# Second layer's feed-forward of a four-layer decoder as one block, two token chunks in the two halves of the partitions

**Trace summary.** How to read it: one execution, slowest core, us unless ns; L and a number is a source line. 1 busy time by engine, 2 the same in 40 slices (tenths; PEclk the granted TensorE clock), 3 DMA queues, 4 the chain that set the end, 5 groups by cost and what they waited for, 6 DMA issues and landing times. The chain is left out here.

```text
span 2859.0 us, 45328 instructions
## 1 busy us (share of the span) xinstructions
PE 2439.3 (85%) x17844; PEld 1843.0 (64%) x17844; DVE 1516.2 (53%) x1963; ACT 1088.7 (38%) x1925; POOL 471.3 (16%) x335
## 2 busy tenths in 40 slices
PE   5899889698887888698798859999789989699995
PEld 3666667575776554464445538999666666489993
DVE  3555548395674871581796862222367768501114
ACT  2566546242332443473102631211156656233331
POOL 1223210111001000110101011222134410122221
PEclk7999999697787998798899978999889999689996
DMA  7999910130000000210000044666400000545552
GB/s 213 323 326 331 302 55 2 38 110 21 1 0 17 1 5 12 75 70 11 8 0 12 1 169 159 218 218 217 162 33 2 2 16 2 196 139 182 184 169 94
DMA packets 201374, 292.74 MB, mean 102 GB/s; under 512 B 14520, under 2 KB 180432, under 8 KB 187472
## 3 DMA queue, kind: packets, MB, share of 16 engines
q1 hardware_dynamic: 193696, 269.57, 28.8%
q0 software_dynamic: 7488, 20.46, 2.2%
HBM read 218.69 MB, written 71.30 MB: 101 GB/s over the span
## 5 line engine op out<-in xcount | busy, mean ns | idle before, releaser
L2322 PE MATMUL psum<-L_ffn_tile_in,L_ffn_first 128*128 128x128 f32 x2964 | 347.6, 277 | 0.0
L2322 PEld LDWEIGHTS psum<-L_ffn_tile_in,L_ffn_first 128*128 128x128 f32 x2964 | 341.2, 194 | 0.1
L2360 PE MATMUL psum<-L_ffn_second,L_ffn_places 128*128 x1092 | 248.8, 379 | 1.2 <-DVE L_ffn_tile_out L2646 0.7
L2360 PEld LDWEIGHTS psum<-L_ffn_second,L_ffn_places 128*128 128x128 f32 x1092 | 201.5, 190 | 26.1 <-issue 2.0
L623 ACT COPY L_xattn_probsT<-psum 77x512 f32<-77x512 f32 x256 | 135.6, 577 | 83.6 <-PE psum L502 83.6
L2464 ACT ACTIVATE L_ffn_places<-psum,L_ffn_first 128x128 f32<-128x128 f32 x312 | 88.9, 368 | 189.6 <-PE psum L2322 189.6
L502 PE MATMUL psum<-identity,L_xattn_probs 128*77 128x128 f32 x1024 | 140.7, 282 | 15.0 <-ACT L_xattn_probsT L623 14.9
L2646 DVE TENSOR_SCALAR L_ffn_tile_out<-psum,L_ffn_slot 128x256 f32<-128x256 f32 x39 | 18.9, 484 | 248.6 <-PE psum L2360 248.6
L2284 POOL DMA_INDIRECT L_ffn_out_rows<-L_ffn_tile_out,L_ffn_put_at x78 | 77.0, 987 | 438.6 <-ACT L_ffn_tile_out L2471 226.0
L502 PEld LDWEIGHTS psum<-identity,L_xattn_probs 128*77 128x77 f32 x1024 | 117.0, 150 | 35.0 <-ACT L_xattn_probs L616 18.5
L2621 DVE TENSOR_SCALAR L_ffn_rows_in<-L_ffn_rows_in,L_ffn_slot 128x256 f32<-128x256 f32 x39 | 13.8, 355 | 212.7 <-DMA L_ffn_rows_in<-L_ffn_token_rows,L_ffn_take_at 212.6
(11 more groups left out here) (409 smaller groups left out, 5109.4 us busy)
## 6 DMA issues: line engine op xcount, KB each, us to landing
L_ffn_first<-in_L_ffn_first SPq DMA_DIRECT2D x39, 1408.0 KB, 6.1
L_ffn_first<-in_L_ffn_first SPq DMA_DIRECT2D x39, 1028.0 KB, 5.0
rel_scores<-L_attn_by_distance SPq DMA_DIRECT2D x16, 1024.0 KB, 9.6
L_attn_scores<-rel_scores SPq DMA_DIRECT2D x16, 1024.0 KB, 7.6
rel_probs<-L_attn_probs SPq DMA_DIRECT2D x16, 1024.0 KB, 8.8
L_attn_probs_by_distance<-rel_probs SPq DMA_DIRECT2D x16, 1024.0 KB, 7.5
L_ffn_gates<-L_ffn_gate_dram SPq DMA_DIRECT2D x16, 1024.0 KB, 4.8
rel_scores<-L_attn_by_distance SPq DMA_DIRECT2D x16, 512.0 KB, 8.6
```

The source lines that it names most:

```text
L2322: mm = nc.tensor.matmul(ps[:, bank, o:o + P], first[:, i % W1_BUFS, src[k]:src[k] + P], xT[:, i % 2, k, :], start=(k == 0), stop=(k == KT ...
L2360: mm = nc.tensor.matmul(ps[:, Y_BANK, 0:D], h[:, i % 2, m, :], second[:, bass.ds(e * (MT * D) + m * D, D)], start=(m == 0), stop=(m == MT ...
```

**Old kernel.**

- time, median of 3 runs: 2852.54 us (2846.31 to 2859.07)
- profiled execution, its own time: 2860.79 us
- its span in the trace: 2859.0 us
- granted TensorE clock, mean: 0.896 of full speed
- TensorE matmul busy: 2439.3 us, 85%
- VectorE busy: 1516.2 us, 53%
- ScalarE busy: 1088.7 us, 38%
- GpSimd busy: 471.3 us, 16%

**Task.**

```python
def L1_ffn(x):                                        # x: 2048 x 256
    xn = _layernorm(x)
    spikes = _sigmoid(xn @ enc_w + enc_b)             # 256 -> 512
    cont = spikes @ s2c_w + s2c_b                     # 512 -> 64
    p = _softmax(relu(cont @ r_w1 + r_b1) @ r_w2 + r_b2)     # 64 -> 64 -> 8 experts
    gates = the two largest of the 8, scaled to a sum of 1
    mixed = sum over e of gates[e] * (relu(cont @ e_w1[e] + e_b1[e]) @ e_w2[e] + e_b2[e])   # 64 -> 256 -> 64
    rates = _sigmoid(mixed @ c2s_w + c2s_b)           # 64 -> 512
    y = _sigmoid(rates @ dec_w + dec_b)               # 512 -> 256
    return x + _layernorm(y) * ln_g + ln_b
```

**Modification.** The blocks of the stage up to the output norm become one block, `spiking_mixture`; the output norm stays as it was. All products are fp32. Two chunks of 512 tokens form a pair `q`: the first lies in partitions 0 to 63, the second in 64 to 127, wherever the stage has 64 channels. Products that contract 64 channels (`expert_hidden`, `rate`) take their rows from one half of the partitions, so the two chunks use two strips of 64 rows; products that give 64 channels (`contract`, `expert_out`) write one half, two strips of 64 columns. The router's two layers use block-diagonal weights of 128 rows. The gates of an expert are spread over the partitions by a product with a 0/1 matrix (`chooser`), and VectorE weighs each expert's output, not its hidden values, and adds it in SBUF. The choice of two finds the largest twice, for each pair of chunks. The second pair's encoder is issued among the first pair's contraction and router, the first pair's rates and decoder among the second pair's experts. Weights are all loaded at the block's start. `Norm` is a class that other stages use already: the same work as `layernorm`, with one square root for all tokens.

```diff
-def two_layers(core, name, w, src, rows, dst, out_rows, out_tiles, last_fn, parts=None, third=None):
...
+def spiking_mixture(core, name, w, best_first):
     nc = core.nc
     ps = core.psum
+    F = P // 2
+    M1 = w["enc_w"].shape[1] // P
+    MH = w["e_w1"].shape[2] // P
+    PAIRS = NCH // 2
+    CT = CH // P
+    N2 = 2 * CT
+    ENC_BANK, CONT_BANK, GATE_BANK, Y_BANK, SPREAD_BANK = 5, 7, 4, 5, 7
     with Stage(core, name) as st:
+        norm = Norm(st, core.x, core.xn)
+        enc_w = st.buf("enc_w", [P, KT, M1 * P])
+        s2c_w = st.buf("s2c_w", [P, M1, F])
+        r_w1 = st.buf("r_w1", [P, P])
+        r_w2 = st.buf("r_w2", [P, 2 * E])
+        e_w1 = st.buf("e_w1", [P, E, MH * P])
+        e_w2 = st.buf("e_w2", [P, E, MH, F])
+        c2s_w = st.buf("c2s_w", [P, M1 * P])
+        dec_w = st.buf("dec_w", [P, M1, D])
...
+        spikes = st.buf("spikes", [P, PAIRS, 2, M1, CH])
+        cont = st.buf("cont", [P, PAIRS, CH])
+        router = st.buf("router", [P, PAIRS, CH])
+        p = st.buf("p", [P, PAIRS, N2, E])
...
+        gT = st.buf("gatesT", [2 * E, PAIRS, CH])
+        gates = st.buf("gates", [P, 2, CH])
+        hidden = st.buf("hidden", [P, 2, MH, 2, CH])
+        gated = st.buf("gated", [P, CH])
+        mixed = st.buf("mixed", [P, PAIRS, CH])
+        rates = st.buf("rates", [P, M1, 2, CH])
+        first_loads = [(enc_w[:], w["enc_w"].rearrange("(k p) n -> p k n", p=P)), (enc_b[:], w["enc_b"])]
...
+        RATES_AT, DEC_AT = {1: (0, 1), 2: (2, 3)}, {3: 0, 4: 1, 5: 2, 6: 3}
+        def hidden_unit(q, e, m):
+            rates_before = sum(len(v) for k, v in RATES_AT.items() if k < e) if q == 1 else 0
+            return (q * E + e) * MH + m + rates_before
+        def rates_unit(q, m):
+            if q == 1:
+                return 2 * E * MH + M1 + m
+            e = next(k for k, v in RATES_AT.items() if m in v)
+            return hidden_unit(1, e, MH - 1) + 1 + RATES_AT[e].index(m)
+        def pair_banks(unit):
+            return slice(2 * (unit % 2), 2 * (unit % 2) + 2)
+        def dec_bank(q, u):
+            return GATE_BANK + (u % 2 if q == 1 else 0)
+        def strip(r):
+            return slice(r * F, (r + 1) * F)
         with nc.Block() as block:
             @block.sync
             def _(sp):
...
+            @block.gpsimd
+            def _(pool):
+                norm.pair_squares(pool)
             @block.tensor
             def _(pe):
+                def encode(q, r, m):
+                    u = (q * 2 + r) * M1 + m
+                    if m == 0:
+                        pe.wait_ge(norm.normed.sem, norm.normed.at(q * 2 + r + 1))
+                    if u >= 2:
+                        pe.wait_ge(spiked.sem, spiked.at(u - 1))
+                    c = q * 2 + r
+                    for k in range(KT):
+                        mm = nc.tensor.matmul(ps[:, ENC_BANK + u % 2, :], enc_w[:, k, m * P:(m + 1) * P],
+                                              xn[:, k, c * CH:(c + 1) * CH], start=(k == 0), stop=(k == KT - 1))
+                    mm.then_inc(enc_done.sem, 1)
+                def contract(q):
+                    pe.wait_ge(spiked.sem, spiked.at((q + 1) * 2 * M1))
+                    if q >= 1:
+                        pe.wait_ge(logits_taken.sem, logits_taken.at(q))
+                    for m in range(M1):
+                        for r in range(2):
+                            mm = nc.tensor.matmul(ps[strip(r), CONT_BANK, :], s2c_w[:, m, :], spikes[:, q, r, m, :],
+                                                  start=(m == 0), stop=(m == M1 - 1), skip_group_check=True)
+                    mm.then_inc(cont_done.sem, 1)
+                def route(q):
+                    pe.wait_ge(cont_moved.sem, cont_moved.at(q + 1))
+                    if q >= 1:
+                        pe.wait_ge(gates_moved.sem, gates_moved.at(q))
+                    nc.tensor.matmul(ps[:, GATE_BANK, :], r_w1[:], cont[:, q, :], start=True, stop=True).then_inc(router_done.sem, 1)
+                def logits(q):
+                    pe.wait_ge(router_moved.sem, router_moved.at(q + 1))
+                    for t in range(CT):
+                        mm = nc.tensor.matmul(ps[:, CONT_BANK, t * 2 * E:(t + 1) * 2 * E], router[:, q, t * P:(t + 1) * P], r_w2[:],
+                                              start=True, stop=True)
+                    mm.then_inc(logits_done.sem, 1)
+                def turn_gates(q):
+                    pe.wait_ge(weighted.sem, weighted.at(q + 1))
+                    for t in range(CT):
+                        mm = nc.tensor.transpose(ps[0:2 * E, GATE_BANK, t * P:(t + 1) * P],
+                                                 p[:, q, 2 * t:2 * t + 2, :].rearrange("p r e -> p (r e)"), core.ident[:])
+                    mm.then_inc(gates_turned.sem, 1)
+                def wait_pair(unit):
+                    if unit >= 2:
+                        pe.wait_ge(banks_moved.sem, banks_moved.at(unit - 1))
+                def expert_hidden(q, e, m):
+                    unit = hidden_unit(q, e, m)
+                    wait_pair(unit)
+                    for r in range(2):
+                        mm = nc.tensor.matmul(ps[:, 2 * (unit % 2) + r, :], e_w1[strip(r), e, m * P:(m + 1) * P],
+                                              cont[strip(r), q, :], start=True, stop=True)
+                    mm.then_inc(banks_done.sem, 1)
+                def expert_out(q, e):
+                    n = q * E + e
+                    pe.wait_ge(banks_moved.sem, banks_moved.at(hidden_unit(q, e, MH - 1) + 1))
+                    if n >= 2:
+                        pe.wait_ge(taken.sem, taken.at(n - 1))
+                    for m in range(MH):
+                        for r in range(2):
+                            mm = nc.tensor.matmul(ps[strip(r), Y_BANK + n % 2, :], e_w2[:, e, m, :], hidden[:, e % 2, m, r, :],
+                                                  start=(m == 0), stop=(m == MH - 1), skip_group_check=True)
+                    mm.then_inc(y_done.sem, 1)
+                def spread_gates(q, e):
+                    n = q * E + e
+                    pe.wait_ge(gates_moved.sem, gates_moved.at(q + 1))
+                    if n >= 1:
+                        pe.wait_ge(spread_moved.sem, spread_moved.at(n))
+                    nc.tensor.matmul(ps[:, SPREAD_BANK, :], chooser[:, e, :], gT[:, q, :], start=True, stop=True
+                                     ).then_inc(spread.sem, 1)
+                def rate(q, m):
+                    unit = rates_unit(q, m)
+                    wait_pair(unit)
+                    pe.wait_ge(added.sem, added.at((q + 1) * E))
+                    for r in range(2):
+                        mm = nc.tensor.matmul(ps[:, 2 * (unit % 2) + r, :], c2s_w[strip(r), m * P:(m + 1) * P],
+                                              mixed[strip(r), q, :], start=True, stop=True)
+                    mm.then_inc(banks_done.sem, 1)
+                def decode(q, u):
+                    r, mo = divmod(u, KT)
+                    n = q * 2 * KT + u
+                    pe.wait_ge(banks_moved.sem, banks_moved.at(rates_unit(q, M1 - 1) + 1))
+                    if n >= 1:
+                        pe.wait_ge(dec_moved.sem, dec_moved.at(n if n <= 4 else n - 1))
+                    for m in range(M1):
+                        mm = nc.tensor.matmul(ps[:, dec_bank(q, u), :], dec_w[:, m, mo * P:(mo + 1) * P], rates[:, m, r, :],
+                                              start=(m == 0), stop=(m == M1 - 1))
+                    mm.then_inc(dec_done.sem, 1)
+                norm.means(pe)
+                norm.variances(pe)
+                norm.spreads(pe)
+                pe.wait_ge(first_loaded.sem, first_loaded.at(16 * len(first_loads)))
+                for r in range(2):
+                    for m in range(M1):
+                        encode(0, r, m)
                 pe.wait_ge(loaded.sem, loaded.at(16 * len(loads)))
+                encode(1, 0, 0)
+                contract(0)
+                encode(1, 0, 1)
+                route(0)
+                encode(1, 0, 2)
+                logits(0)
+                encode(1, 0, 3)
+                for m in range(M1):
+                    encode(1, 1, m)
+                pe.wait_ge(norm.normed.sem, norm.normed.at(NCH))
+                for m in range(MH):
+                    expert_hidden(0, 0, m)
+                turn_gates(0)
+                contract(1)
+                expert_hidden(0, 1, 0)
+                route(1)
+                expert_hidden(0, 1, 1)
+                logits(1)
+                pe.wait_ge(logits_taken.sem, logits_taken.at(2))
+                expert_out(0, 0)
+                spread_gates(0, 0)
+                for e in range(2, E):
+                    for m in range(MH):
+                        expert_hidden(0, e, m)
+                    expert_out(0, e - 1)
+                    spread_gates(0, e - 1)
+                    if e == 4:
+                        turn_gates(1)
```

(222 more changed lines are left out.)

99 lines of the change are left out of this document (29 added, 70 removed).

**Effect.** Faster: a run takes 3.0% less time than it did.

| | before | after |
|---|---|---|
| time, median | 2850.87 us (2846.31 to 2859.07, 4 runs) | 2764.40 us (2763.07 to 2776.32, 4 runs) |
| ratio after to before | | 0.9703, 95% interval 0.9668 to 0.9738 |
| span of the profiled execution | 2859.0 us | 2774.5 us |
| start of the feed-forward's norm to start of its output norm | 272.1 us | 184.7 us |
| scaling of the norm to start of the output norm | 259.4 us | 171.1 us |

A forecast was written before the change was run, and what follows sets the result against it. TensorE was to bound the merged block: 71 us full products, 80 strips, 4 logits and gate turns, 2 norm end, 20 waits, 177 us against 259. With 82 us gone the forecast was 2771 us, range 2747 to 2805.

The forecast's parts named there:

- TensorE would set the pace of the new block: Feed-forward block as one stream on TensorE: ScalarE (about 80 us) and VectorE (about 40) stay below it.
- the 160 products in strips: Products in two strips on TensorE: 0.50 us each, 80 us together, against 139 us one after the other.
- a factor of 1.75 between one strip and two: Estimated gain of two strips side by side on TensorE, giving 0.50 us per product.
- a factor of 3 with four strips of 32: Read from the profile: 0.33 us instead of 0.87 by rows, 0.163 against 0.49 by columns.
- the 82 full products: Encoder 32, decoder 32, gates spread 16, router 2, on TensorE at 0.87 us each: 71 us.
- 20 us of waits: Allowance for TensorE's waits in the new block: choice chain, small steps, last weighting and rates, the rest scattered.
- The choice: Wait for the choice chain in the new block, allowed about 5 us.
- the small steps around it: Waits for the small steps around the choice chain, allowed 4 us.
- the last expert's weighting and the rates: Waits at the last expert's weighting and the rates, allowed 6 us.
- the 177 that were forecast: Scaling of the second layer's first norm to its output norm: 177 us against 259, so 82 us go.
- the norm keeps its length: The norms' length was to stay unchanged.
- the experts before were held by VectorE and TensorE together: Experts in the kernel before: VectorE 94.8 and TensorE 99.7 us busy in a stretch of 120.

**Why the prediction was right.**

The main cause of the 86.5 us is that two products of 64 rows or 64 columns run on TensorE at the same time. With the 160 products made full ones, and all else kept, the kernel took 2825.4 us, and the stretch of the feed-forward between the two norms took 232.2 us where the changed kernel takes 171.1: 61 us of the 88 that this stretch lost. The second cause is that loads and short steps no longer stand alone between blocks: with the work cut into four blocks that load for themselves the stretch was 31 us longer, of which 22 came with the loads and the norm's own block and 9 with the order and the block ends. About 8 of the 31 us are not waits: with the same 520 matmul instructions TensorE was busy for 166.2 us in place of 158.6, at a granted clock of 0.89 in place of 0.98. With both undone the stretch was 97 us longer, 4 more than the two parts, and 8 longer than before the change. So the rest of the change (one fp32 product for three fp32r ones, gates spread by TensorE, and whatever else differs) costs 8 us on balance: 61.2 + 31.2 + 4.3 - 8.4 = 88.3.

Point by point:

- That TensorE would set the pace of the new block: right. It was busy for 158.6 of 171.1 us, ScalarE for 76.1 and VectorE for 36.0.
- That the 160 products in strips would take 80 us: measured 80.0. The reason given was a factor of 1.75 between one strip and two, guessed from a factor of 3 with four strips of 32. The runs show another make-up of the same number: the factor is 2 (an instruction of each strip begins every 0.43 us, 7 ns apart), and 0.15 to 0.20 us is lost each time the stream goes from strips of rows to strips of columns or to full products. That the two make-ups meet at 80 is luck. The Trainium skill, "TensorEngine Tiling (Array Packing)", Key Properties, says that a change of the tiling mode drains the engine; the trace agrees, with 0.15 to 0.20 us at each change.
- That a product in one strip would be no cheaper alone: assumed, and shown. With both chunks in the same strip eight instructions took 3.65 us at full clock, with two strips 1.94. The Trainium skill, "TensorE: Matmul & The Clock Gate", "Why this matters for your kernels", says of products of 32 rows that one alone takes as long as one of 128 and that the gain is concurrency; this run agrees for 64.
- That the 82 full products would cost 71 us: mis-sized by 6 us. Their groups show 28.8 + 28.6 + 17.9 + 2.1 = 77.4 us, mostly since each spread of the gates, a single product of two instructions between two switches of the strips' shape, takes 1.12 us in the profile (1.05 from start to start) and not 0.87. These sums overlap at their edges; all of TensorE's work is 158.6 us, against 157 forecast.
- That 20 us of waits would remain: mis-sized, 12.5 us. The choice took 5.3 (5 were allowed), but the small steps around it hid almost wholly behind the next pair's products, 0.3 against 4, and the last expert's weighting and the rates took 2.3 + 1.5 + 1.2 us against 6. With 7.5 us less of waits and 1.6 us more of work the stretch came out 6 us under the 177 that were forecast, and the time 7 us under the forecast.
- That the clock plays no part: the sum had no term for it. It rose from 0.88 to 0.98 in the stretch, and TensorE's work at half clock fell from 27.8 us to 5.6, an estimated 11 us of the gain. The sum did not need the term, since it counted the new kernel's products at full clock and subtracted from the measured 259 us.
- That the norm keeps its length: nearly. Start to scaling took 12.7 us before and 13.7 after.
- That the experts before were held by VectorE and TensorE together: true as far as TensorE waited 9.4 us for VectorE there. But what was put in its place costs TensorE more than that. The kernel before made a full product in three fp32r instructions that began 0.23 us apart, 0.69 us for the three; the full fp32 product takes 0.86. Without strips, and with the blocks and loads as before, the experts took 133 us where they had taken 109.

**What to carry to other kernels.**

Price a small product as a full one, then ask what can run beside it: two chunks in the two halves of the partitions made 160 products cost 80 us where 148 were needed. Keep products of one kind of strip together, since each switch cost 0.15 to 0.20 us here, and alternate the strips at least every four instructions: four ahead of four lost nothing, eight ahead of eight did. When blocks are merged, look at the first wait of each block for its own loads: four of them were 28 us of this stage, and the products beside them ran at half clock.

**What the runs showed of the hardware.**

- Strips are served beside each other beyond the order of the stream: with four instructions of one strip ahead of four of the other, nothing was lost (31.1 us against 31.0 for the experts' second products). With eight ahead of eight, instructions began four alone, four times two at once and four alone, and the contractions took 12.8 us in place of 8.5. The Trainium skill, "TensorE: Matmul & The Clock Gate", Part 3, says that matmuls start strictly in the order of the stream. The trace does not fit that: one strip alone starts an instruction every 0.43 us, so of two that begin 6 ns apart one must be the second strip's, ahead of the first strip's sixth. The measurement decides, with this open: the records do not name the strip.
- After 5.3 us of idle TensorE behind the choice, the granted clock fell to half (1.2 GHz) from 1134.0 to 1137.4 us: the same contraction took 3.65 us for the first pair and 4.82 for the second.
- With 160 products in one strip only, TensorE was busy without a gap from 1152.4 to 1303 us, and yet the granted clock fell twice, to 0.56 over one stretch of 14 us. In the other kernels here the clock fell among the experts' products or just ahead of them only behind a wait. The cause was not sought further.
